# Two buffers for attention's modulated rows, one buffer fewer for the experts' sums, and new places for the first layer's work

## What was changed

`h_tok` gets two buffers, used in turn. norm1 writes straight into `h_tok` instead of into `xhatA`, and waits for the attention of batch b-2 instead of that of b-1; only norm2's result goes to `xhatA`. The places of the norms move from 27 to 7 places ahead of a batch's attention to 50 to 42 places ahead, which is beside the key sums of the batch before; x is loaded earlier to match, x of batch 1 in the setup. `f_tok` has one buffer, so the shared expert's output of batch b waits for the combination of batch b-1. Some temporaries of the setup lie in other tiles. Some twenty places of the first layer have other numbers.

```
 PLAN_A = dict(
-    rows_first=-24, x_in=31.3, rows_in=48.6, stats1=27.2, norm1=22.6, stats2=14, norm2=6.6,
-    sim=15.3, sim_max=14.7, sim_exp=16.5, gated=23, wo=26.4, f_stats=29.8, router=40, r_sig=40.9, route=41.3,
-    s1_act=24.6, s_mul=41.6, s2_out=50.6, xs_in=4.5, w_second=-1.6, combine=8, x_out=10, rows_l1=13.5, rows_turn=22
+    rows_first=-46, x_in=53.1, rows_in=62, units_in=56.2, stats1=50, rstd1=49, norm1=46.9, stats2=43.8, rstd2=39,
+    norm2=41.8, sim=13.5, sim_max=15.4, sim_exp=15.0, gated=16.7, wo=24.9, f_stats=29.9, router=39.4, r_sig=52.7,
+    route=36.0, s1_act=25.7, s_mul=40.4, s2_out=51.8, xs_in=2.9, w_second=-1.2, combine=8.7, x_out=14,
+    rows_l1=13.4, rows_turn=23.0                       (all others as before)
 PLAN_LAST = dict(
-    s1_act=36.3, rank=37.5
+    s1_act=37.0, rank=39.1                             (all others as before)
...
-            h_tok = sb("h_tok", [P, TT, D])
+            h_toks = [sb(f"h_tok{i}", [P, TT, D]) for i in range(2)]
-            f_both = sbF("f_both", [P, KD * S + 2 * TT * D])
+            f_both = sbF("f_both", [P, KD * S + TT * D])
...
             def setup_sync():
+                sp.dma_start(xA[1][:, :, :], x_in_v[1]).then_inc(x_in.sem(1), 16)      # after W_out and b_out
...
             def att_vector(b):
-                x, x1 = xA[b % 3], x1_at(b)
+                x, h_tok, x1 = xA[b % 3], h_toks[b % 2], x1_at(b)
                 yield x1 - PLAN_A["stats1"]
                 norm_stats(norm1, b, x)
                 yield x1 - PLAN_A["norm1"]
-                if b:
-                    dve.wait_ge(*n_turned.all(b - 1))
-                norm_apply(norm1, b, x, xhatA)
+                if b >= 2:
+                    dve.wait_ge(*x1_made.all(b - 2))
+                norm_apply(norm1, b, x, h_tok)
                 yield x1 - PLAN_A["norm1"] + 2
-                    dve.wait_ge(*hb_made.all(b - 1))
-                dve.tensor_tensor(h_tok[:, :, :], xhatA[:, :, :], row_of(b, CA)...
+                dve.tensor_tensor(h_tok[:, :, :], h_tok[:, :, :], row_of(b, CA)...
...
                 yield x1 - PLAN_A["norm2"]
+                if b:
+                    dve.wait_ge(*n_turned.all(b - 1))
                 norm_apply(norm2, b, h_tok, xhatA)
...
             def att_pool(b):
-                yield x1 - 23
+                yield x1 - PLAN_A["rstd1"]
                 norm_rstd(norm1, b)
-                yield x1 - 11
+                yield x1 - PLAN_A["rstd2"]
                 norm_rstd(norm2, b)
...
             def ffn_scalar(b):
-                    if b >= 2:
-                        act.wait_ge(*x2_made.all(b - 2))
-                    act.activation(pair_of(f_tok[b % 2], n), ...
+                    if b:
+                        act.wait_ge(*x2_made.all(b - 1))
+                    act.activation(pair_of(f_tok, n), ...
```

More of the change, by code:

```diff
@@ L38 @@
 PLAN_A = dict(
[L39 to L46, removed]
+    units_in=56.2, rstd1=49, rstd2=39, rows_first=-46, rows_l0=-1, parts_high=3, parts_low=1.5, rows_l1=13.4,
+    rows_turn=23.0, n_low=-0.1, unit=7.0, stretch=1.87, after=72.0, last=55.2, last_gap=2.4, turn=68.2, x_in=53.1,
+    rows_in=62, rates=37.1, stats1=50, norm1=46.9, stats2=43.8, norm2=41.8, q_mul=7.1, q_add=9.2, sim=13.5,
+    sim_max=15.4, sim_exp=15.0, gated=16.7, wo=24.9, wo_add=26.2, f_stats=29.9, f_rstd=36.7, f_norm=34.7, f_turn=38,
+    fT=39.4, router=39.4, r_sig=52.7, route=36.0, shared=37.1, s1_act=25.7, s_mul=40.4, rank=43.2, slots=43.9,
+    s2=51.2, s2_out=51.8, scatter=48.5, xs_in=2.9, w_list=5, w_first=7.5, w_second=-1.2, xsT=0.3, e_act=1.2,
+    eo_out=9.9, gather=3, combine=8.7, x_out=14, experts=(6, 10, 12.2, 17, 20, 22.4, 25.5, 28, 33.5, 36))
 PLAN_LAST = dict(
     f_stats=31.7, f_rstd=31, f_norm=32, f_turn=34.5, fT=34.8, router=38.5, r_sig=36, route=36.3, shared=36.5,
-    s1_act=36.3, s_mul=37.9, rank=37.5, e_act=1.7, eo=1.6, eo_out=8.2, gather=19.7, combine=27.3, x_out=29,
+    s1_act=37.0, s_mul=37.9, rank=39.1, e_act=1.7, eo=1.6, eo_out=8.2, gather=19.7, combine=27.3, x_out=29,
     slots=41.6, s2=47.9, s2_out=48.7, scatter=44.0)
@@ L312, in adaln_kernel @@
             smax, esum, rsum, attn_sum = (sb(n, [P, KH]) for n in ("smax", "esum", "rsum", "attn_sum"))
-            f_both = sbF("f_both", [P, KD * S + 2 * TT * D])
+            f_both = sbF("f_both", [P, KD * S + TT * D])
             fT = f_both[:, 0:KD * S].rearrange("p (k s) -> p k s", k=KD)
-            f_tok = [f_both[:, (1 + i) * KD * S:(2 + i) * KD * S].rearrange("p (t d) -> p t d", t=TT) for i in range(2)]
+            f_tok = f_both[:, KD * S:].rearrange("p (t d) -> p t d", t=TT)
             s_tmp = sbF("s_tmp", [P, 2, S])
@@ L334, in adaln_kernel @@
                             .rearrange("p (k n) -> p k n", k=KD) for tile in (vg_T, qk_tok))
-            c_tok, c_act, sgn, mag = (e_buf[0:B, i, j, :].rearrange("b (l d) -> b l d", l=2)
-                                      for i in range(2) for j in range(2))
-            rows = f_both[0:B, 0:2 * NMOD * D].rearrange("b (l n) -> b l n", l=2)
+            c_tok, c_act = (xhatF[0:B, 2 * i:2 * i + 2, :] for i in range(2))
+            sgn, mag = (s_tmp[0:B, i, :].rearrange("b (l d) -> b l d", l=2) for i in range(2))
+            rows = [tile[:, 0:NMOD * D] for tile in (f_both[0:B, :], e_buf[0:B, :, :, :].rearrange("b i j s -> b (i j s)"))]
             w_hid = w_exp[:, 0:2, :, :].rearrange("p w k d -> p (w k d)").rearrange("p (k n) -> p k n", k=KD)
@@ L402, in store_rows @@
                     sp.wait_ge(mod_step.sem, FIRST_ROWS + MOD_STEPS * (l + 1))
-                    sp.dma_start(mod_rows[l].rearrange("b j d -> b (j d)"), rows[:, l, :]).then_inc(mod_stored.sem, 16)
+                    sp.dma_start(mod_rows[l].rearrange("b j d -> b (j d)"), rows[l]).then_inc(mod_stored.sem, 16)
                 for l in range(2):
@@ L476, in setup_scalar @@
                         act.wait_ge(mod_made.sem, 1 + 3 * l + c + 1)
-                        act.activation(rows[:, l, c * 512:(c + 1) * 512], banks[1 + 3 * l + c][0:B, :], ACT.Copy).then_inc(rows_made.sem, 1)
+                        act.activation(rows[l][:, c * 512:(c + 1) * 512], banks[1 + 3 * l + c][0:B, :], ACT.Copy).then_inc(rows_made.sem, 1)
             def parts_scalar():
@@ L507, in rows_tensor @@
                     for j in range(NMOD * KD):
-                        i = pe.transpose(bank[:, j * B:(j + 1) * B], rows[:, l, j * P:(j + 1) * P], ident[0:B, 0:B])
+                        i = pe.transpose(bank[:, j * B:(j + 1) * B], rows[l][:, j * P:(j + 1) * P], ident[0:B, 0:B])
                     i.then_inc(modT_turned.sem, 1)
@@ L521, in modulation_vector @@
                 for which in (CA, CB):
-                    r = rows[:, l, which * D:(which + 1) * D]
+                    r = rows[l][:, which * D:(which + 1) * D]
                     dve.tensor_scalar(r, r, 1.0, None, ALU.add).then_inc(mod_step.sem, 1)
@@ L525, in modulation_vector @@
                 for which in (GA, GB):
-                    r, s, m = rows[:, l, which * D:(which + 1) * D], sgn[:, l, :], mag[:, l, :]
+                    r, s, m = rows[l][:, which * D:(which + 1) * D], sgn[:, l, :], mag[:, l, :]
                     dve.wait_ge(mod_step.sem, done)
@@ L575, in att_sync @@
                     sp.wait_ge(*x_stored.all(b - 3))
-                if b:
+                if b >= 2:
                     sp.dma_start(xA[b % 3][:, :, :], x_in_v[b]).then_inc(x_in.sem(b), 16)
-                else:
+                elif b == 0:
                     return
@@ L588, in att_sync @@
                 for u in range(per * (b - 1), min(per * b, UNITS)):
-                    yield x1_at(b) - PLAN_A["rows_in"] + PLAN_A["unit"] * (u - per * (b - 1) + 1)
+                    yield x1_at(b) - PLAN_A["units_in"] + PLAN_A["unit"] * (u - per * (b - 1) + 1)
                     if u < KF // 2:
@@ L611, in att_vector @@
                     dve.wait_ge(*rowsA_in.all(b))
-                    dve.wait_ge(*hb_made.all(b - 1))
                 else:
                     dve.wait_ge(mod_step.sem, FIRST_ROWS)
-                dve.tensor_tensor(h_tok[:, :, :], xhatA[:, :, :], row_of(b, CA).broadcast_to([P, TT, D]), ALU.mult
+                dve.tensor_tensor(h_tok[:, :, :], h_tok[:, :, :], row_of(b, CA).broadcast_to([P, TT, D]), ALU.mult
                                   ).then_inc(h_step.sem, 1)
@@ L671, in att_pool @@
             def att_pool(b):
-                x1 = x1_at(b)
-                yield x1 - 23
+                h_tok, x1 = h_toks[b % 2], x1_at(b)
+                yield x1 - PLAN_A["rstd1"]
                 norm_rstd(norm1, b)
-                yield x1 - 11
+                yield x1 - PLAN_A["rstd2"]
                 norm_rstd(norm2, b)
@@ L870, in ffn_vector @@
                 x, x1, r = xA[b % 3], x1_at(b), rt[b % 2]
-                f = f_tok[b % 2]
                 yield x1 + plan_of(b)["f_stats"]
@@ L979, in experts_vector @@
             def experts_vector(b):
-                x, f = xA[b % 3], f_tok[b % 2]
```

(7 more changed lines are left out.)

## The program it belongs to

```
def attention0(x, ...):                       # first layer, 8 batches of 512 tokens x 256
    normed = layernorm(x) * ln_g + ln_b       # x here is already layernorm(x0) * (1 + ca) + sa
    v, gate = split(silu(normed @ W_hidden + b_hidden))
    qk = silu(normed @ W_qk + b_qk)
    q, k = qk * os_gamma[0] + os_beta[0], qk * os_gamma[1] + os_beta[1]
    sim = einsum("bid,biD->bdD", q, k) / seq_len          # the key sums, 512 x 512
    out = v * sum(softmax(sim), -1) * gate
    return out @ W_out + b_out + x

def ffn0(x, ...):                             # shared expert, and 2 of 8 routed experts for each token
    shared = (silu(x @ sw1) * (x @ sw3)) @ sw2
    gates, idx = top-2 of sigmoid(x @ router_w.T), normalized
    return shared + sum(gates * gelu(x @ ew1[idx]) @ ew2[idx])

x = x + ga * attention0(layernorm(x) * (1 + ca) + sa)
x = x + gb * ffn0(layernorm(x) * (1 + cb) + sb)
# second layer: a state-space scan and a large MLP, built in the same way (not touched by the change)
```

## The kernel as it stood

| what | us |
|---|---|
| median of 3 runs | 2558.83 (2557.65 to 2562.32) |
| profiled execution, its own time | 2549.51 |
| its span in the profile | 2547.7 |
| TensorE busy | 2278.8 (89%) |
| VectorE busy | 1745.6 (69%) |
| ScalarE busy | 1376.8 (54%) |
| GpSimd busy | 1336.5 (52%) |

### Profiler output for the unedited kernel

One profiled execution on the slowest core, in us unless ns is written; L12 is line 12 of the kernel. 1 busy time (PEld: TensorE's weight loads), 2 busy tenths in 40 slices (PEclk: granted clock), 3 DMA queues, 4 the chain that ended last, 5 costly groups with the idle time before them and its releaser, 6 DMA issues.

```text
span 2547.7 us, 27225 instructions
## 1 busy us (share of the span) xinstructions
PE 2278.8 (89%) x8584; PEld 1482.8 (58%) x8584; DVE 1745.6 (69%) x2791; ACT 1376.8 (54%) x1822; POOL 1336.5 (52%) x1152
## 2 busy tenths in 40 slices
PE   7798999999999876789989989989998998998978
PEld 3576666766767532245655655655655654655666
DVE  6446455455454578997797797797797798687730
ACT  3143442533525364467757757666666766766622
POOL 4225143252342254666765755855766756667733
PEclk9799999999999998899989999999999998999989
DMA  7254556544554564445645745644645645546623
GB/s 251 64 164 155 168 170 200 166 143 139 159 163 153 165 188 120 132 127 147 184 116 142 197 116 144 186 120 141 181 128 148 180 127 152 161 125 178 170 76 91
DMA packets 253774, 384.52 MB, mean 151 GB/s; under 512 B 19168, under 2 KB 160112, under 8 KB 253632
## 3 DMA queue, kind: packets, MB, share of 16 engines
q1 hardware_dynamic: 223408, 281.07, 38.2%
q0 software_dynamic: 30224, 101.73, 13.0%
HBM read 345.67 MB, written 47.55 MB: 154 GB/s over the span
## 4 chain that ended last, share of the span: by engine, by line
PE 60%; DVE 15%; issue 11%; ACT 7%; POOL 6%; DMA 1%; DVEq 0%; POOLq 0%; SPq 0%; ACTq 0%
PE bank L235 25%; PE bank L1582 8%; PE bank L241 8%; PE bank L242 8%; DVE bank L1504 3%; DVE w_st L1512 3%; POOL d_in L1494 3%; PE bank L1107 2%; POOL f1L L1660 1%; DVE cv L1322 1%; PE bank L1784 1%; PE bank L1785 1%; PE bank L764 1%; PE bank L766 1%; PE bank L765 1%
## 5 line engine op out<-in xcount | busy, mean ns | idle before, releaser
L1494 POOL TENSOR_TENSOR d_in<-u,bc 128x512 f32<-128x512 f32 x512 | 659.0, 1296 | 364.4 <-DMA bc<-bc_rows 299.1
L1504 DVE TENSOR_TENSOR_SCAN bank<-bank,d_in 128x512 f32<-128x512 f32 x512 | 625.6, 1222 | 97.4 <-ACT bank L1560 65.9
L1582 PE MATMUL bank<-w_st,ident 128*128 128x512 f32 x1024 | 540.0, 643 | 87.0 <-DVE w_st L1512 86.6
L1560 ACT ACTIVATE bank<-dt,a_neg 128x512 f32<-128x512 f32 x512 | 348.3, 689 | 440.5 <-DVE w_st L1512 439.1
L1512 DVE TENSOR_TENSOR w_st<-bank,bc 128x512 f32<-128x512 f32 x512 | 344.6, 673 | 121.6 <-PE bank L1582 121.3
L241 PE MATMUL bank<-f1H,w_ring 128*128 128x512 f32 x768 | 359.0, 467 | 53.1 <-ACT raw L1391 24.0
L1582 PEld LDWEIGHTS bank<-w_st,ident 128*128 128x128 f32 x1024 | 196.3, 201 | 306.9 <-DVE w_st L1512 178.0
L242 PE MATMUL bank<-f1L,w_ring 128*128 128x512 f32 x768 | 309.9, 404 | 0.0
L241 PE MATMUL bank<-f0H,w_ring 128*128 128x512 f32 x512 | 230.7, 451 | 3.9 <-POOL f0L L1660 3.5
L1660 POOL TENSOR_TENSOR f0L<-mid,f0H 128x512 fp32r<-128x512 f32 x128 | 170.0, 1328 | 111.0 <-DVE f0H L1688 81.8
L241 PEld LDWEIGHTS bank<-f1H,w_ring 128*128 128x128 f32 x768 | 150.3, 196 | 130.8 <-issue 79.5
(11 more groups left out here) (213 smaller groups left out, 3970.7 us busy)
## 6 DMA issues: line engine op xcount, KB each, us to landing
bc<-bc_rows SPq DMA_DIRECT2D x256, 512.0 KB, 5.0
w_ring<-w_units POOLq DMA_DIRECT2D x160, 512.0 KB, 4.2
w_exp<-L_ffn_ew SPq DMA_DIRECT2D x240, 256.0 KB, 4.4
eo_rows<-eo SPq DMA_DIRECT2D x56, 256.0 KB, 4.2
xs<-xs_rows SPq DMA_DIRECT2D x24, 512.0 KB, 4.0
w_units<-h_T SPq DMA_DIRECT2D x16, 512.0 KB, 6.7
xA<-L_attn_x SPq DMA_DIRECT2D x8, 512.0 KB, 5.8
x_mid<-xA SPq DMA_DIRECT2D x8, 512.0 KB, 2.8
```

What stands on the lines that cost most here:

```text
L1494: pool.tensor_tensor(d_in[:, nth(b, s) % IN, :], u[:, c, :], rows_tile(b, use)[:, 0, :], ALU.mult).then_inc(in_made.sem, 1)
L1504: dve.tensor_tensor_scan(bank[:, :], bank[:, :], d_in[:, nth(b, s) % IN, :], 0.0, ALU.mult, ALU.add).then_inc(scanned.sem, 1)
L1560: act.activation(state_bank(b, s)[:, :], dt[:, c, :], ACT.Exp, scale=a_neg[:, c, n:n + 1]).then_inc(dA_made.sem, 1)
L1582: pe.matmul(y_bank(c)[:, :], ident[:, :], w_st[:, nth(b, s) % WG, :], start=False, stop=(n == NST - 1)).then_inc(summed.sem, 1)
```

## A guess before measuring

TensorE was taken to set the first layer's pace, so only its idle time could be won, with the second layer untouched. 5 us at batch 1 plus 9 us at the down product made 14 of 2558.8 us: 2545 us, range 2529 to 2560.

## Measured

New time over old: 0.9912, so faster.

| | before | after |
|---|---|---|
| median, us | 2557.65 (2549.68 to 2562.32, 5 runs) | 2533.45 (2531.42 to 2541.24, 5 runs) |
| ratio to before, 95% interval | | 0.9912 (0.989 to 0.9934) |
| profiled execution, its own time | 2549.51 | 2541.24 |
| end of the first layer in the trace (start of the second layer's first transposes) | 841.2 | 818.3 |
| the rest of the span | 1706.5 | 1721.2 |

The change saves 24 us by the medians. The second layer's instructions are the same; its length is not, as the busy times of the two parts show. First the kernel before, then the changed one: start:end, length, then PE, PEld, DVE, ACT, POOL, and last the granted clock, the DMA share and GB/s.

A forecast was written before the change was run, and what follows sets the result against it.

The forecast's parts named there:

- The start of batch 1: TensorE's one 3.5 us wait for xhatA, in batch 1, goes with a little of what follows: 5 us in all.
- The down product: Shared expert's down product L1107: third gate product ahead of the combination gives 1 to 2 us a batch, about 9 us.
- Only its idle time can be won: First layer, TensorE sets the pace: only its idle 5.8 us per 85 us, 15.6 us around the first two batches.
- That ends few of TensorE's waits, though: Moving both norms beside the key sums ends only TensorE's single xhatA wait, 3.5 us in batch 1; 5 us in all.
- The reading of the chain: End of a batch on VectorE: last gate product at 322.01 us behind the combination, norms after it, 322.69 to 331.67 us.
- One buffer for the experts' sums costs nothing: Single f_tok buffer: its new wait is for the combination, which ends before the down product does; no cost.
- The way to the other side: Norm waits for x amid key sums, VectorE delays the maxima: 3 us a batch, six batches, 2577 us; slower 0.14.

The follow-up runs named there:

- the two places put back: Changed kernel with s_mul 40.4 put back to 41.6 and combine 8.7 to 8, nothing else; median 2549.92 us, ratio 0.9965 to the kernel before.

## Afterwards

### Why the prediction was right in direction and range, and short in size

The forecast was 14 us less (2545 of 2558.8 us), within 2529 to 2560; measured were 24 us less. The direction and both places of the gain (the start of batch 1, and the start of the shared expert's down product) were right; one term was half its size, and one step gave the gain to the wrong part of the change.

**The main cause.** The change shortens VectorE's work that TensorE waits for at the end of a batch. Before, TensorE stood idle for 3.5 us (3.1 us in batch 2) before the shared expert's down product in each of batches 1 to 6, since a bank was freed only by the third of VectorE's four gate products (the multiplications that the down product reads), and that stood on VectorE behind the combination of the routed experts' rows (5.8 us) and, in five of the six batches, the next batch's first norm operation (1.46 us). Afterwards the wait was 1.13 us. From each batch's second transposes (of the rows for the router and the shared expert) to the next batch's first ones TensorE took 31.7 to 35.3 us before and 27.9 to 31.3 us after: 20.4 us less in six batches. Of these 13.8 us are the wait (3.5 us in five batches and 3.1 us in one, less 1.13 us in each). The other 6.6 us are TensorE's own work at a higher granted clock.

**The start of batch 1: 5 us forecast, 4.9 measured.** The first transposes of batch 1 stood behind a norm whose power waited for eight scatters on GpSimd. With the change, batch 1 began 2.7 us sooner, and its attention took 71.6 instead of 73.8 us, since the half clock (granted clock 0.5 for 6.8 us) that followed the 3.5 us wait was gone.

**The down product: 9 us forecast, 18.1 measured.** This is the term that was mis-sized: 20.4 us less in the stretches named above, less 2.3 us that attention of batches 2 to 6 takes longer (71.6 instead of 71.1 us). The forecast had 1 to 2 us a batch; the wait alone fell by 2.4 us, and the clock gave about 1 us more. The trace before had the clock's part in it: the down product took 8.6 to 8.8 us in the batches where it came behind the wait, and 7.07 us in batch 0, which has no such wait. "Only its idle time can be won" was the step behind this: TensorE was busy 7.5 us less in the changed kernel's first layer with the same work.

**"That ends few of TensorE's waits, though".** This step, said of moving the norms away from the batch's end, failed. The forecast held the norms' move worth 5 us and the new place of the gate products the rest. With the norms moved alone (and the buffers changed for it), all other places as before, the first layer ended 13.0 us sooner and the kernel's median was 2541.9 us, ratio 0.9943: 5.0 us at batch 1, as forecast, and 7.9 us of waits, since the norm operation ahead of the third gate product was gone and the wait fell to 2.1 us. With the third gate product put first alone, and the norms left at the end of the batch, the first layer ended 7.8 us later and the kernel was slower, ratio 1.0039: TensorE waited 2.5 us for the fourth product, and then up to 2.5 us more for the next batch's normalized rows (xhatA). Their chain on VectorE ended 12.1 us after the shared products instead of 10.9, as the combination now began later, while TensorE was ready about 2.5 us sooner in four of the six batches. So nothing was won at the batch's end, and attention took 8.1 us more, since the granted clock fell to 0.5 behind the waits for xhatA of 2.2 and 2.5 us. With both (and the other places of the change) the first layer ended 22.9 us sooner. In the changed kernel the same step was worth 11.9 us, by the kernel that put these two places back: 13.0 for the norms and 11.9 for the two places, less 1.9 for the other places, make the 22.9 us but for rounding. So the product's place does not pay by itself: the norms' move is what lets it pay. A list of TensorE's waits showed only one wait for xhatA because, in the other batches, the norm chain ended just before TensorE came: 1.0 to 1.2 us before in five batches (in batch 5 the operation ended at 644.75 us and the transposes began at 645.7 us), and less than 0.1 us before in one.

**The reading of the chain.** The forecast took the gate product at 322.01 us for the last one, with the norms behind it. It is the third of four; the norm's first operation follows at 322.61 us and the fourth product at 323.92. And this is batch 2, the one batch of six in which the third product ran ahead of the norm operation: in batch 5 the norm operation began at 635.16 us and the third product at 636.54. So what the norms' move frees was not to be seen in that row.

**One buffer for the experts' sums costs nothing: no cost is seen.** ScalarE's write of the down product's result still waits for TensorE, in batch 5 until 623.1 us, and the combination of the batch before had ended at 619.6 us. No run changed the buffer alone.

**The way to the other side: did not come.** The fear was that VectorE's norm would wait for x in the middle of the key sums. It waited for x once in the whole kernel, 4.9 us at the start of the program, where the kernel before waited 4.5 us. With the norms moved alone attention took 71.13 us a batch against 71.14 in batches 2 to 6. The 0.5 us a batch that the changed kernel adds to attention comes from the other new places; of these only a new wait of TensorE for the experts' activation is seen, 0.24 us a batch. What the rest is stays open.

**The clock.** In the kernel before the granted clock was 0.5, the lower of the two levels (1.2 of 2.4 GHz), within the down product of all six batches, where TensorE had waited 3.1 or 3.5 us, and the down product took 1.5 to 1.8 us longer for it than in batch 0. The Trainium skill says in "TensorE: Matmul & The Clock Gate", What's actually happening, that the array's clock is either full or half and nothing between; the traces agree: their granted values are 0.5 and 1.0 alone. With waits of 2.1 to 2.3 us (norms moved alone, or the two places put back) this came in four of six batches, and with waits of 1.1 us in none. But the length of the wait does not settle it: with 2.5 us it came in two of six down products when the third gate product was put first alone, and in all six in a kernel in which routing came behind the first gate product as well. And waits of only 1.1 to 1.6 us ahead of the router's product were followed by it in four of batches 1 to 6 before and in five after. So the net gain of the clock is 6.6 us in these stretches, not six times 1.8. The waits and the falls go together, but no run changed the clock by itself, and what decides on a fall stays open.

**What is settled and what not.** The first layer's share is: 22.9 us in the first pair of traces, 23.1 us in the second trace of the change, at granted clocks that repeat. The second layer took 1706.5 to 1721.2 us in seven traces with the same instructions, and 1717.1 and 1721.2 us in the two traces of the change. The medians of the change fell by 24.2 and 21.8 us, about as much as the first layer, so no lengthening of the second layer by the change is seen. In the other four kernels the change of the median and that of the first layer differ by 2.5 to 6.3 us, in both directions. Why the second layer scatters stays open.

### What to carry to other kernels

A wait on the busiest engine names one releaser, but what is worth moving is everything that stands ahead of that releaser in its engine's queue; list those operations one by one, as the norm operation here held 1.4 us of a wait of 3.5 us. Look at more than one batch: in one of the six the order was another. Before crediting a reordering, follow what ends second: here the norm chain had 1 us of slack, and the reordering alone made the kernel slower (1.0039) until that chain was moved away too. Count idle gaps of TensorE with the slower matmuls behind them: here 2.4 us less of wait a batch brought about 1 us more by the clock, and a kernel that moved a wait of 2.5 us ahead of attention lost 8.1 us there.

### What the runs showed of the hardware that was not expected

The falls of TensorE's granted clock in the first layer are part of the program and not noise: two executions of the changed kernel had them at the same places (about 194, 296, 395, 600 and 699 us, within 0.3 us), and each batch's time came again within 0.1 us. Ahead of the down product, waits of 2.1 to 2.3 us were followed by the half clock in four of six batches, in two kernels, and waits of 1.1 us in none; ahead of the router's product it came behind waits of 1.1 us too.

VectorE ran its queue in order here: in the kernel before the third gate product's inputs were there at about 630.3 us (halfway through the shared products that TensorE began at 626.72 us and that take 7.11 us), and it ran at 636.54 us, behind the combination and the norm. The Trainium skill says the same of VectorE's queue in "PSUM — Partial Sum Buffer", Engine vs sequencer instructions; the trace agrees.
